# Graph attention with residual and layer norm: the last two whole blocks in three passes, an earlier flag, one residual moved

### What does this kernel compute?

```python
h = x @ W.T
src, dst = h @ a1, h @ a2
e = leaky_relu(src[:, None] + dst[None, :], negative_slope=0.2)
e = where(adj == 0, -9e15, e)
h_prime = softmax(e, axis=1) @ h
out = layernorm(x + h_prime)
```

### What was edited?

Blocks 59 and 63 leave the list of whole blocks, so they get `w_hi` and `w_lo` and three passes. Tile 4's residual goes from one VectorE instruction to a division on ScalarE and an addition on GpSimd. ScalarE's division for a group stands ahead of the normalisation two groups earlier. The matrix product that counts the unsafe values stands between the two halves of the tile products, VectorE writes the flag in the first of the four groups, and SyncE loads it behind the first output's DMA.

```diff
-WHOLE = tuple(range(3, BLOCKS, 4))
+LAST_WHOLE = 55
+WHOLE = tuple(range(3, LAST_WHOLE + 1, 4))
...
-ACT_TILES = (0, 2)
+ACT_TILES = (0, 2, 4)
...
                 sp.dma_start(out_v[:, part, :], res[:, part, :]).then_inc(out_written, 16)
+                if r == 0 and g == 0:
+
+                    sp.wait_ge(flag_ready, 1)
+                    flag = sp.value_load(unsafe[0:1, 0:1], min_val=0, max_val=1)
+            return flag if r == 0 else None
...
-            write_out(sp, 0)
+            flag = write_out(sp, 0)
             sp.wait_ge(out_written, 16 * NORMS)
-            sp.wait_ge(flag_ready, 1)
-            flag = sp.value_load(unsafe[0:1, 0:1], min_val=0, max_val=1)
...
+                if g + 2 < NORMS:
+                    act_divide(act, r, g + 2)
                 if g + 1 < NORMS:
                     act_normalise(act, r, g)
-                if g + 2 < NORMS:
-                    act_divide(act, r, g + 2)
...
                 vec_finish(dve, r, g, norm)
-            if r == 0:
-                dve.wait_ge(worst_counted, 1)
-                nc.vector.tensor_scalar(unsafe[:, :], count[:, 0:1], 0.0, None, ALU.is_gt).then_inc(flag_ready, 1)
+                if r == 0 and g == 0:
+                    dve.wait_ge(worst_counted, 1)
+                    nc.vector.tensor_scalar(unsafe[:, :], count[:, 0:1], 0.0, None, ALU.is_gt).then_inc(flag_ready, 1)
...
             pe_products(pe, r, 0)
-            pe_products(pe, r, 1)
             if r == 0:
 
                 pe.wait_ge(worst_ready, 1)
                 nc.tensor.matmul(count, ones[:, :], found[:, 4:5].to_broadcast([P, 2]),
                                  start=True, stop=True).then_inc(worst_counted, 1)
+            pe_products(pe, r, 1)
...
             with pe.If(flag > 0):
+                wait_product_used(pe, 0, ACT_TILES[-1])
+                wait_product_used(pe, 0, VEC_TILES[-1])
                 pe_src(pe)
                 pe_round(pe, 1)
```

### What did one profiled run look like?

How to read it: one execution, slowest core, us unless ns; L and a number is a source line. 1 busy time by engine, 2 the same in 40 slices (tenths; PEclk the granted TensorE clock), 3 DMA queues, 4 the chain that set the end, 5 groups by cost and what they waited for, 6 DMA issues and landing times.

```text
span 226.4 us, 2663 instructions; the slowest of 8 cores (224.2 to 226.4 us)
## 1 busy us (share of the span) xinstructions
PE 207.8 (92%) x780; PEld 145.7 (64%) x780; DVE 187.2 (83%) x194; ACT 132.2 (58%) x310; POOL 147.1 (65%) x72
## 2 busy tenths in 40 slices
PE   5677898999999999999999999999999999999940
PEld 3525555576777767676767685858585858587730
DVE  0049999798989898989898989898989999790580
ACT  2059769756666666666666666666666672341460
POOL 0046866787878787777878786969695989900200
PEclk9699999999999999999999999999999999999996
DMA  3999999999999999574755465646554700000023
GB/s 72 215 374 317 323 337 319 336 338 328 321 341 342 319 326 295 203 216 159 194 178 198 173 192 181 194 171 189 172 205 163 203 9 0 3 0 0 0 93 103
DMA packets 14292, 45.84 MB, mean 202 GB/s; under 512 B 1856, under 2 KB 4416, under 8 KB 13376
## 3 DMA queue, kind: packets, MB, share of 16 engines
q1 hardware_dynamic: 14272, 45.62, 62.7%
HBM read 44.57 MB, written 1.05 MB: 201 GB/s over the span
## 4 chain that ended last, share of the span: by engine, by line
PE 78%; DMA 5%; DVE 4%; POOL 4%; SPq 3%; issue 2%; ACT 1%; POOLq 0%
PE acc L725 52%; PE acc L736 24%; DMA x_sb<-x 5%; POOL w_lo L391 4%; SPq L325 2%; DVE res L622 1%; DVE x_work L277 1%; PE sum_ps L774 1%; PE row_ps L774 1%; PE sum_ps L790 1%; DVE bn L650 1%; DVE sum_ps L582 1%; DVE w L551 1%; ACT res L518 0%; ACT w_hi L475 0%
## 5 line engine op out<-in xcount | busy, mean ns | idle before, releaser
L391 POOL TENSOR_TENSOR w_lo<-w,w_hi 128x1024 fp32r<-128x1024 f32 x48 | 114.6, 2395 | 37.0 <-ACT w_hi L475 24.3
L475 ACT CAST w_hi<-w 128x1024 fp32r<-128x1024 f32 x47 | 49.3, 1050 | 59.9 <-DVE w L551 59.9
L551 DVE SCALAR_TENSOR_TENSOR w<-row_ps,node_q,adj_sb 128x1024 f32<-128x1024 f32 x63 | 80.4, 1277 | 1.5 <-PE acc L736 1.5
L585 DVE SCALAR_TENSOR_TENSOR sum_ps<-w,node_v,sum_ps 128x1024 f32<-128x1024 f32 x63 | 80.6, 1279 | 0.1
L725 PE MATMUL acc<-w_hi,x_hi 128*128 128x512 f32 x192 | 57.7, 421 | 1.6 <-ACT w_hi L468 1.4
L736 PE MATMUL acc<-w,x_whole 128*128 128x512 f32 x128 | 57.7, 592 | 0.0
L725 PE MATMUL acc<-w_lo,x_hi 128*128 128x512 f32 x192 | 52.2, 394 | 2.8 <-POOL w_lo L391 2.8
L725 PE MATMUL acc<-w_hi,x_lo 128*128 128x512 f32 x192 | 51.3, 389 | 0.0
L725 PEld LDWEIGHTS acc<-w_hi,x_hi 128*128 128x128 f32 x192 | 35.6, 188 | 17.1 <-issue 11.0
L725 PEld LDWEIGHTS acc<-w_lo,x_hi 128*128 128x128 f32 x192 | 35.5, 188 | 12.6 <-POOL w_lo L391 5.6
L725 PEld LDWEIGHTS acc<-w_hi,x_lo 128*128 128x128 f32 x192 | 36.0, 188 | 7.6
(11 more groups left out here) (56 smaller groups left out, 73.8 us busy)
## 6 DMA issues: line engine op xcount, KB each, us to landing
adj_sb<-adj SPq DMA_DIRECT2D x64, 512.0 KB, 6.2
x_sb<-x SPq DMA_DIRECT2D x7, 1024.0 KB, 15.0
rows_t<-x_rows_t SPq DMA_DIRECT2D x2, 512.0 KB, 9.8
x_sb<-x SPq DMA_DIRECT2D x2, 512.0 KB, 10.1
res<-x_rows SPq DMA_DIRECT2D x1, 1024.0 KB, 22.9
out<-res SPq DMA_DIRECT2D x4, 256.0 KB, 2.3
w_nat<-W SPq DMA_DIRECT2D x1, 256.0 KB, 3.1
w_t<-W_t SPq DMA_DIRECT2D x1, 256.0 KB, 19.7
```

The costliest lines, as they stand in the source:

```text
L391: nc.gpsimd.tensor_tensor(w_lo[:, b % RING, :], w[:, b % RING, :], w_hi[:, b % RING, :].bitcast(F32), ALU.subtract).then_inc(lo_ready, 1)
L475: nc.scalar.copy(w_hi[:, b % RING, :], w[:, b % RING, :]).then_inc(hi_ready, 1)
L551: nc.vector.scalar_tensor_tensor(w[:, b % RING, :], row_ps[:, :], node_q[:, b:b + 1], adj_block(b).bitcast(U32), ALU.max, ALU.min).then_in ...
L585: made = nc.vector.scalar_tensor_tensor(sum_ps[:, :], w[:, b % RING, :], v, sum_ps[:, :], ALU.mult, ALU.add)
```

### How fast was the old version?

| what | value |
|---|---|
| time, median of 3 runs | 228.37 us (228.15 to 229.7) |
| profiled execution | 228.21 us |
| its span, slowest core | 226.4 us (cores 224.2 to 226.4) |
| PE busy | 207.8 us, 92% |
| DVE busy | 187.2 us, 83% |
| ACT busy | 132.2 us, 58% |
| POOL busy | 147.1 us, 65% |
| chain that ended last, PE's part | 78% |
| `w_lo` of one block on POOL (L391) | 2395 ns |
| `divided` of one tile on ACT (L512) | 474 ns |
| residual of one tile on DVE (L622) | 0.45 to 0.48 us |

### Did it help?

The kernel now needs 0.86% less time.

The changed kernel takes 226.7 us (median of 10 runs, 226.13 to 227.69) against 228.47 us for the kernel before in the same rounds: ratio 0.9914, 95% interval 0.9891 to 0.9937. That is 1.8 us less by the two medians, 2.0 us less by the ratio. The profiled execution took 226.5 us.

What follows compares the result with a forecast made beforehand. The prediction took TensorE's gapless matrix products to bound the last blocks. Passes 1.4 us, less 0.5 us in the epilogue, plus 1.3 us at the exit save 2.2 us, giving 226.2 us; range 225.2 to 227.6.

Steps and rivals of the forecast that it cites:

- first term: Last blocks on TensorE: two blocks in passes instead of whole save about 1.4 us, paid in full.
- third term: Exit after VectorE's last write: with the flag early, engines leave sooner; gain 0.5 to 2 us, likely 1.3.
- The epilogue loses 0.5 us: Epilogue: ScalarE's first normalisation starts some 0.8 us later; after VectorE's slack, about 0.5 us of loss stays.
- 0.3 us of slack: Epilogue loop: VectorE had 0.3 us to spare, which absorbs part of ScalarE's 0.8 us delay.
- SyncE was not last: Exit: SyncE drains at 224.6 us, VectorE at 226.2, so removing SyncE's own load was counted as no gain.
- The rival: Epilogue and exit: normalisation about 0.8 us later in each of four groups, VectorE's jump still 5 us; about 230.2 us.
- GpSimd's two further `w_lo`: Last blocks: GpSimd gets two more of 2.4 us each, but stands several microseconds ahead of TensorE; no new wait.

### Why the number came out, and which steps did not

The main cause of the measured gain is that the early flag lets TensorE leave long before the end. In the changed kernel TensorE loaded the flag at 214.4 us and drained at 218.9, where VectorE wrote last at about 220.9; before, it loaded at 221.3, just behind VectorE's last write, and drained at 225.9. With TensorE's load alone held back to VectorE's last write, and all else as changed, the kernel took 229.95 us against 229.09 for the kernel before: ratio 1.0027 (1.0002 to 1.0053) in place of 0.9914. Nothing of the gain is left. The early flag without the passes and without tile 4's move gave about half of the gain (ratio 0.9958); the passes gave none without the early flag (1.0025).

The forecast was 226.2 us, the result 226.7. The forecast was a sum of three terms, and each, as a stretch of the span, came out near its size; two statements about what these terms depend on were wrong. That the first term could be counted in full was luck: the prediction did not look at the time outside the span, and its third term happened to remove what the first one costs there.

- **Two blocks in passes save 1.4 us: right in the span, wrong as time by itself.** From block 55 to the first tile product 28.43 us became 27.02. The prediction took this as paid in full. With the passes alone the slowest span fell by 1.35 us and the time rose by 0.25%, since the time outside the span (the time of a run less its slowest core's span) went from 1.83 to 3.83 us. The passes lengthen TensorE's program by 2048 bytes. The kernel before, with as many bytes of never-executed code on TensorE alone, showed the same: 3.93 us outside, ratio 1.0085. In the changed kernel the program is as long (64 bytes more) but TensorE is gone early, and the time outside is 1.91 us; with TensorE late it is 4.01. So the passes pay only with the early flag.
- **The epilogue loses 0.5 us: right, 0.39 measured.** ScalarE's first normalisation started 5.11 us after the first tile product, 4.44 before: 0.67 us later, where about 0.8 was forecast. Of this 0.27 us was gone by the second group, which fits the 0.3 us of slack that the prediction named without a row for it. Tile 4's move alone cost 0.18 us and the early count 0.07; the rest is both together. The move of tile 4, meant in the prediction only as a cost, is one: alone it did not make the kernel faster (0.9997, interval 0.9974 to 1.0019).
- **The exit, from VectorE's last write to the end of the span, gains 1.3 us: right in size, 1.19 measured, and only in part by the path forecast.** The engines no longer jump over the second round together, and VectorE loads the flag 0.7 us before its last write ends, where it was 0.1 after (medians of the cores). Its drain came 3.4 us after that write in place of 4.7. The end moved less, since SyncE then drained 3.6 us after the write and was last on seven of eight cores. VectorE's own time from load to drain fell from 4.6 to 4.1 us. With TensorE alone late again it was 4.55, but with SyncE's load alone late, and TensorE early, it was 4.4; so what shortens it is not shown.
- **SyncE was not last, so its load's move is worth nothing: wrong.** It was not last before, draining at 224.6 us against VectorE's 226.2; it also loaded the flag 2.1 us behind the other four, not together with them. Once the others leave earlier it is, since it waits for the last output. With its load put back behind that wait, all else as changed, the exit took 4.84 us in place of 3.93, and the ratio was 0.9942. Of the 1.19 us, 0.28 would be left. SyncE drained 0.51 us after the last output had landed, and 1.31 us before the change; but the landing itself took 3.1 us from its issue in place of 2.2 (medians of the cores), so SyncE is no earlier against VectorE's last write than before.
- **The rival, with ScalarE's normalisation 0.8 us later in each group and VectorE's jump still 5 us, fell.** The delay was met once and did not grow: 0.67 us at the first group, 0.40 at the second and third, 0.39 at the last write. VectorE drained 3.4 us after its last write.

GpSimd's two further `w_lo` made no wait, as forecast: the matrix products of the last blocks stand without a gap in the chain of waits. The last `w_lo` was finished 6.1 us ahead of its first use before, and is 2.4 us ahead now (medians of the cores).

What the 2 us outside the records are is shown as to their cause (the length of TensorE's program together with a late exit), not as to their inside, since no row covers them. They may be the loading of code. The Trainium skill, "Runtime: NRT & Kernel Launch", section "Instruction fetch mechanics", says that code is streamed in blocks of 16 KiB by each sequencer's own DMA queue, and that a taken branch whose target isn't at hand must wait for its block. The traces agree on the branch: the jump over the second round took 3.5 to 5.0 us from load to drain (medians of the cores of each run) on ScalarE, VectorE and TensorE, and 1.2 us on GpSimd, which has the fewest instructions of the four (72 in the profile before, ScalarE 310); and instruction queues move data in just that time. They agree on 16 KiB only for queue q8, which follows TensorE: its packet begins 1.8 to 2.4 us after TensorE's load in every run. On queue q14 the packets are of 8 KiB. This is the queues' part of the transfers in the kernel before, from 219 us to the end (packets, MB, share):

```profile
q14 instruction: 5, 0.04, 2.0%
q8 instruction: 1, 0.02, 1.1%
```

That the 2 us are such a load behind the last barrier, needed when TensorE's closing code begins in a new block and long done when it leaves early, is an inference, and the packets alone do not bear it out. With TensorE leaving at the end, a packet of 16 KiB on q8 begins just behind the last record, 0.3 us by the median of the cores, with the longer program (3.93 us outside) but also in the kernel before (1.83 us outside). In the changed kernel this packet begins 5.1 us ahead of the end, and the number of q8 packets, eight, is the same in all runs. So it is not one block more; that the longer program has to wait for this packet and the shorter one does not was not tested, nor was where the block's border lies.

### What carries over to other kernels?

A run-time branch over a long, skipped part costs its engine microseconds (3.5 to 5.0 us here); write the flag as early as its data allows, and let each engine load it as soon as its own work is done. An end that several engines reach together yields only when all of them are moved: here TensorE's load put back alone brought the exit from 3.93 to 5.22 us, and SyncE's alone to 4.84. Compare the time with the slowest core's span in every run: a change that is right in every row can lose its gain outside them, and code that never runs can do it.

### What did the runs show of the hardware?

- Time less slowest span (medians) was 1.8 to 2.0 us in five kernels and 3.7 to 4.0 us in the five where TensorE's program was 2 KB longer and TensorE also left at the end; nothing lay between.
- The last output's transfer got slower as the flag got early: SyncE waited 1.7 to 2.4 us for its landing before, and 2.2 to 2.8 us in the changed kernel. Other engines' jumps fall into it there; that they are the cause was not tested. TensorE's early jump is not needed for it: with TensorE late again and the flag early, the landing still took 3.1 us from its issue, against 2.2 before (medians of the cores).
